# Row normalisation of the linear-attention part: two-input form, half of it in the projection, with the state rows and a spreading step re-ordered

### Which function is being tuned?

```python
x = L0_attn_hidden_states
xn = (x - mean(x)) / sqrt(var(x) + 1e-5)
# linear attention: q, k, v are rows of xn times Wq, Wk, Wv, 16 heads of 16
q, k = taylor_feature_map(q), taylor_feature_map(k)   # 1, x, squares, pairs (153 features)
kv = cumsum(k[..., None, :] * v[..., :, None], axis=2)
y = einsum('bhtD,bhtdD->bhtd', q, kv)
denom = sum(q * cumsum(k, axis=2), axis=-1) + EPS
y = (y / denom) @ Wo.T
out = x + y + two_layer_transformer(xn)
```

### Which lines change?

The row normalisation takes the reciprocal deviation as a second tensor, broadcast along the row, and not as a per-row scalar. Tiles 4 to 7 of a batch are normalised at the start of `project`, not in groups 2 and 3 of `attention`; tiles 0 to 3 stay there, two to a group, behind the third mask. The spreading is in two places: the shuffle stays ahead of the third mask, the multiplication with `keep_s` (`keep_den`) stands behind it. The copy of the key rows into `psi` is ScalarE's (`linear_rows`), with a semaphore of its own. The state rows of group 0 are built behind the third mask and not behind the second.

```diff
--- before.py
+++ after.py
@@ -141,6 +141,7 @@
         pairs_ready = sem("pairs_ready")
         ksum_ready = sem("ksum_ready")
         psi_rest = sem("psi_rest")
+        linear_ready = sem("linear_ready")
         state_ps = sem("state_ps")
         state_kept = sem("state_kept")
         turned_ps = sem("turned_ps")
@@ -379,8 +380,8 @@
                     dve.wait_ge(rstd_ready, b + 1)
                     if b >= 1:
                         dve.wait_ge(stored, 16 * (2 * b - 1))
-                v.tensor_scalar(xn[:, t, :], xs[:, t, :], mv[:, t, 0:1], rstd[:, t:t + 1],
-                                ALU.subtract, ALU.mult).then_inc(xn_ready, 1)
+                v.scalar_tensor_tensor(xn[:, t, :], xs[:, t, :], mv[:, t, 0:1], rstd[:, t:t + 1].to_broadcast([P, DIM]),
+                                       ALU.subtract, ALU.mult).then_inc(xn_ready, 1)
 
             def invert_den(b, g):
 
@@ -391,6 +392,9 @@
 
                 dve.wait_ge(den_out, 16 * (b * (GROUPS - 1) + g + 1))
                 v.stream_shuffle(den[:, :], den[:, :], [ONE[g % 2]] * 32).then_inc(spread, 1)
+
+            def keep_den(b, g):
+
                 dve.wait_ge(spread, 2 * (b * (GROUPS - 1) + g) + 1)
                 v.tensor_scalar_mul(den[:, :], den[:, :], keep_s[:, g % 2:g % 2 + 1]).then_inc(spread, 1)
 
@@ -420,6 +424,8 @@
 
             def project(b, last=None):
                 if last is not None:
+                    for t in range(TILES // 2, TILES):
+                        layer_norm(b, t)
                     for t in range(3):
                         normalise(last, t)
                 for m in range(BLOCKS // 2):
@@ -477,7 +483,6 @@
                         dve.wait_ge(state_ps, group)
                     k = krows[:, g].rearrange("p t h d -> p (t h) d")
                     squares = psi[:, :, ROW_SQUARES:ROW_SQUARES + TD]
-                    v.tensor_tensor(psi[:, :, ROW_LINEAR:ROW_LINEAR + TD], k, k, ALU.max)
                     v.reduce_sum(ksum[:, :], k, AX).then_inc(ksum_ready, 1)
                     dve.wait_ge(ksum_ready, 4 * group + 1)
                     v.tensor_scalar_add(ksum[:, :], ksum[:, :], 1.0).then_inc(ksum_ready, 1)
@@ -497,8 +502,6 @@
                         for t in range(4):
                             tile_stats(following, t)
                     mask_diagonals(g, 1)
-                    if g == 0:
-                        other_rows(0)
                     if g >= 2:
                         spread_den(b, g - 2)
                     if following is not None:
@@ -509,13 +512,14 @@
                             variances(following)
                         if g % 2 and b >= len(later):
                             scale_tables((b - len(later)) * 2 + g // 2)
-                        if g >= 2:
-                            for t in range(2):
-                                layer_norm(following, (g - 2) * TILES // 2 + t)
                     mask_diagonals(g, 2)
+                    if g >= 2:
+                        keep_den(b, g - 2)
                     if following is not None and g >= 2:
-                        for t in range(2, 4):
-                            layer_norm(following, (g - 2) * TILES // 2 + t)
+                        for t in range(2):
+                            layer_norm(following, (g - 2) * 2 + t)
+                    if g == 0:
+                        other_rows(0)
                     mask_diagonals(g, 3)
                     keep_state(g)
                     mask_diagonals(g, 4)
@@ -527,6 +531,7 @@
                         invert_den(b, g - 1)
                 add_before(GROUPS - 1, 1)
                 spread_den(b, GROUPS - 2)
+                keep_den(b, GROUPS - 2)
 
             def scale_tables(quarter):
 
@@ -642,6 +647,15 @@
                     for t in range(3, TILES):
                         copy_out(last, t)
 
+            def linear_rows(b, g):
+                if g == 0:
+                    for half in parts_out:
+                        act.wait_ge(half, 16 * (BLOCKS // 2) * (b + 1))
+                if b or g:
+                    act.wait_ge(state_ps, b * GROUPS + g)
+                a.activation(psi[:, :, ROW_LINEAR:ROW_LINEAR + TD], krows[:, g].rearrange("p t h d -> p (t h) d"), ACT.Copy)\
+                    .then_inc(linear_ready, 1)
+
             def attention(b):
                 first = b * GROUPS * AS
                 for n in range(GROUPS * NU):
@@ -656,12 +670,16 @@
                         if first + s >= AS:
                             act.wait_ge(pv_done, first + s - AS + 1)
                         a.activation(rest_w, ps[:, bank, :], ACT.Square, bias=own_s[:, P:P + 1]).then_inc(squared, 1)
+                        if n // NU + 1 < GROUPS:
+                            linear_rows(b, n // NU + 1)
                     else:
                         if pair == 0 and first + s >= RING:
                             act.wait_ge(pv_done, first + s - RING + 1)
                         w = GH * (s % RING) + 2 * pair
                         a.activation(weights[:, w:w + 2, :], ps[:, bank:bank + 2, :], ACT.Square,
                                      bias=four_s[:, :] if kind == "near" else zero_s[:, :]).then_inc(squared, 1)
+                    if n == 5:
+                        linear_rows(b, 0)
 
             project(0)
             for b in range(B - 1):
@@ -769,6 +787,7 @@
                     group, bank = b * GROUPS + g, unit_bank(n)
                     pe.wait_ge(pairs_ready, group + 1)
                     pe.wait_ge(psi_rest, group + 1)
+                    pe.wait_ge(linear_ready, group + 1)
                     for j in range(PAST):
                         for h in range(GH):
                             last = mm(ps[h * VP:(h + 1) * VP, bank, 0:FORMS], vals[:, j, g * GH + h, :], psi[:, j * GH + h, :],
```

### What does the profiler show before the change?

The page is one execution under the profiler, slowest core; times in us unless marked ns, Lnnn a source line. Parts: engine busy times, 40 slices in busy tenths (PEclk is TensorE's granted clock), DMA queues, the critical chain, the costliest instruction groups (busy, mean ns, idle before and its releaser), DMA issues.

```text
span 3517.9 us, 96731 instructions
## 1 busy us (share of the span) xinstructions
PE 3340.6 (95%) x36960; PEld 2510.5 (71%) x36960; DVE 2762.1 (79%) x8288; ACT 2507.8 (71%) x5597; POOL 1561.5 (44%) x1675
## 2 busy tenths in 40 slices
PE   7888888889699999999999999999999999999999
PEld 4454555445377888878878788788887888878877
DVE  4777777777678888888888888888888888888886
ACT  4667666666477777777777777777777777777775
POOL 4345443445334444444444444444444444444443
PEclk9999999999899999999999999999999999999999
DMA  6656666467322222222222222222222222222211
GB/s 154 127 145 136 146 142 138 102 103 141 109 61 70 62 71 68 64 70 64 68 70 61 72 65 67 71 61 72 65 64 71 65 70 68 62 73 66 69 46 42
DMA packets 289965, 293.94 MB, mean 84 GB/s; under 512 B 40960, under 2 KB 221536, under 8 KB 288992
## 3 DMA queue, kind: packets, MB, share of 16 engines
q1 hardware_dynamic: 289504, 287.74, 34.1%
HBM read 104.89 MB, written 58.73 MB: 47 GB/s over the span
## 4 chain that ended last, share of the span: by engine, by line
PE 72%; DVE 1%; POOL 0%; ACT 0%; issue 0%; DMA 0%; SPq 0%; DVEq 0%; POOLq 0%
PE f_ps L1548 18%; PE f_ps L1656 16%; PE f_ps L1668 9%; PE f_ps L1633 6%; PE f_ps L1612 4%; PE f_ps L1553 3%; PE f_ps L1575 3%; PE f_ps L1593 3%; PE f_ps L1622 2%; PE f_ps L1582 2%; PE f_ps L1661 2%; PE f_ps L1597 2%; PE f_ps L1640 1%; PE f_ps L1534 0%; DVE pr L1299 0%
## 5 line engine op out<-in xcount | busy, mean ns | idle before, releaser
L1219 POOL TENSOR_TENSOR turned<-qk,rot 128x256 f32<-128x256 f32 x512 | 406.3, 814 | 1246.0 <-ACT qk L1431 1232.4
L1548 PE MATMUL f_ps<-wqkv_s,hT 128*128 128x512 f32 x1536 | 706.4, 596 | 9.2 <-DMA hT<-xnT_dram 5.5
L1656 PEld LDWEIGHTS f_ps<-hnT,w_s 128*128 128x128 f32 x5120 | 591.7, 192 | 62.9 <-issue 59.7
L1299 DVE CUSTOM_DVE_ANT_0 pr<-f_ps,masks_s 128x192 f32<-128x192 f32 x1024 | 326.5, 356 | 358.7 <-PE f_ps L1582 356.7
L1656 PE MATMUL f_ps<-hnT,w_s 128*128 128x128 f32 x5120 | 592.6, 275 | 2.5 <-DVE hnT L1356 2.5
L1464 ACT ACTIVATE pr<-pr,nmax,rnorm 128x192 f32<-128x192 f32 x1024 | 545.1, 535 | 43.4 <-DVE nmax L1306 43.4
L1548 PEld LDWEIGHTS f_ps<-wqkv_s,hT 128*128 128x128 f32 x1536 | 277.0, 191 | 272.8 <-issue 185.9
L1316 DVE TENSOR_SCALAR pr<-pr,rsum 128x192 f32<-128x192 f32 x1024 | 446.8, 498 | 9.0
L1668 PE MATMUL f_ps<-w_s,act_u 128*128 128x256 f32 x1536 | 352.8, 380 | 0.0
L663 ACT ACTIVATE weights<-t_ps,four_s 128x1024 f32<-128x1024 f32 x320 | 324.9, 1133 | 12.3 <-PE t_ps L816 12.3
L1226 POOL TENSOR_TENSOR rnorm<-ssq,f_mhalf 128x8 f32<-128x8 f32 x128 | 255.8, 1998 | 163.5 <-DVE ssq L1276 163.5
(11 more groups left out here) (150 smaller groups left out, 6811.6 us busy)
## 6 DMA issues: line engine op xcount, KB each, us to landing
vw<-vw SPq DMA_DIRECT2D x628, 128.0 KB, 2.5
qkT<-parts_dram SPq DMA_DIRECT2D x384, 128.0 KB, 5.6
kT<-kT SPq DMA_DIRECT2D x124, 256.0 KB, 2.7
parts_dram<-shared SPq DMA_DIRECT2D x64, 384.0 KB, 2.6
xnT_dram<-xnT SPq DMA_DIRECT2D x8, 1025.0 KB, 4.6
xs<-x_dram SPq DMA_DIRECT2D x8, 1024.0 KB, 7.3
xn_dram<-xn SPq DMA_DIRECT2D x8, 1024.0 KB, 5.1
attn_dram<-ao SPq DMA_DIRECT2D x8, 1024.0 KB, 9.8
```

The costliest lines, as they stand in the source:

```text
L1219: g.tensor_tensor(turned[:, heads, f], qk[:, heads, z], sines, ALU.mult).then_inc(done, 1)
L1299: last = v.tensor_tensor_reduce(out=chances(h), in0=ps[:, SCORES[p], k * 256:k * 256 + BAND], in1=mask_of(it)[:, HALF - k * HALF:HALF - k ...
L1548: last = mm(ps[:, b, :], rows, wqkv_s[:, l, c, i * INNER:(i + 1) * INNER], start=(c == 0), stop=(c == KC - 1))
L1656: last = mm(ps[:, UP[j // 2], o:o + P], w1_s[:, l, c, half * FULL + j * P:half * FULL + j * P + P], hnT[:, c, :], start=(c == 0), stop=(c ...
```

### How fast was the old version?

| | |
|---|---|
| profiled execution, its own time | 3519.72 us |
| its span | 3517.9 us |
| PE busy | 3340.6 us (95%) |
| DVE busy | 2762.1 us (79%) |
| ACT busy | 2507.8 us (71%) |
| POOL busy | 1561.5 us (44%) |
| `xn_dram<-xn`, 1024 KB, issue to landing | 5.1 us (median of 8) |
| `xs<-x_dram`, 1024 KB, issue to landing | 7.3 us (median of 8) |

### Faster or slower?

Change in run time: -0.38%.

The changed kernel takes 3512.29 us, the median of 10 runs (3504.30 to 3519.89), beside 3523.85 us for the kernel before (10 runs, 3518.69 to 3534.30). The ratio is 0.9962, with a 95% interval of 0.9948 to 0.9976: 12 us or 0.38% faster. The profiled execution took 3512.02 us.

The account below looks back on a forecast made before the run. The prediction took the matrix engine, stopped mostly by waits for masks, to set the pace in the first part. Gains of 63 us less 10 and 3 us make 50 us, so 3473 us, range 3453 to 3497 us.

Parts of the forecast that it names:

- the third mask waits behind the normalisation, 2.77 us for two tiles: In group 2, the third mask waits behind shuffle, multiplication and two tiles of normalisation, which alone take 2.77 us.
- some 3.5 us go from ahead of that mask, and the rest finds room behind it: In groups 2 and 3, only the shuffle stays ahead of the third mask, taking some 3.5 us from ahead of it.
- a two-input operation on 256 columns takes 0.58 us, against 1.39 us a tile: In the row normalisation, a two-input operation on 256 columns takes 0.58 us, against 1.39 us a tile before.
- Group 1 takes 13.9 us and group 2, with normalisation, 18.8; groups 2 and 3 come to 14.8: In the attention, groups 2 and 3 come near 14.8 us, 4.0 us less in each; group 1 takes 13.9 us.
- Group 0 gains about 1 us a batch: In group 0, state rows stand behind the mask that is wanted sooner, which gains about 1 us.
- 10 us for ScalarE's copy, 3 us for the projection: ScalarE's copy loses 1.2 us a batch, 10 us in all; later store and load meeting the projection's transfers, 3 us.
- The feared collision of transfers: Moved store and load hold up the heads' loads in full: 12.4 us in each of seven batches, 87 us, giving 3557 us.

### Why was the prediction wrong?

The prediction said 3473 us (3453 to 3497) and 50 us gained. It was 12 us: right in direction, outside the range. In what follows, a batch has a projection and four groups (0 to 3); in each group VectorE masks five pieces of the weights, and TensorE waits for the masks.

**The main cause.** In groups 2 and 3 VectorE stands still beside GpSimd's operations on yT (the multiplication by the reciprocal denominators, and the sum of two groups), and TensorE then waits for the next mask. The change moves VectorE's work and leaves these operations in place, about 2.5 us each when nothing holds them up. With them cut from 1024 columns to 8 and nothing else changed, the changed kernel took 3464.2 us, 1.86% less than the kernel before, against 0.38% less with them whole. The same cut in the kernel before gave 3478.8 us, 1.49% less. So about 50 us of the time is this hold-up, in the one kernel (1.86 - 0.38 = 1.48%) as in the other (1.49%), but for some 2 us that GpSimd's own work takes at the end; the change itself is worth 15 us with the cut and 12 us without.

**What the waits bring with them.** After some of these waits TensorE's granted clock stood at 1.2 GHz and not 2.4 GHz for a while. Group 2 of the kernel before took 17.1 us in a batch where that did not happen and 18.8 us in one where it did, after the same wait of 3.05 us. In the changed kernel's first part 64.9 us ran at the lower clock, and 34.2 us with GpSimd's operations cut; so by an estimate from these two figures some 15 of the 50 us are the clock, which went down with the waits, and the rest are the waits themselves. In group 3 the change made the waits longer (4.23 us in place of 3.07 us in one batch) and the time at the lower clock too, 37.5 us in eight batches and not 23.9 us; as group 0 had less of it, the sum over the first part hardly changed (64.9 us, 68.3 us before). The prediction had no term for the clock. No run changes the clock alone.

**Predicted: the third mask waits behind the normalisation, 2.77 us for two tiles.** (A tile is 128 rows of the normalisation; two of them stand ahead of the third mask of group 2.) The length was read rightly and its cause was not looked for. In the kernel before, a tile took 0.41 us in the median and 2.47 us at most. The mean of 0.95 us, far above the median, held a wait that the profile books as busy time. Some 2 us of the 2.77 were a wait for GpSimd. The two tiles begin at 421.24 us, and GpSimd's multiplication in the kernel before is this:

```profile
421.41 2.45 POOL L320 TENSOR_TENSOR yT<-yT,den 128x1024 f32<-128x1024 f32 x1 [3.39 <-DVE den L395]
```

**Predicted: some 3.5 us go from ahead of that mask, and the rest finds room behind it.** This step, moving normalisation from ahead of the third mask, failed. The first half came true, TensorE no longer waits for the third mask. But the hold-up fell on the tiles behind it, and in group 3 on the next masks too. In one batch TensorE's wait for the fourth mask is 2.84 us in group 2 and 4.23 us in group 3, where it waited 3.05 and 3.07 us for the third. Over the first part the waits for masks fell only from 60.6 to 53.1 us. Groups 2 and 3 together gave 5.7 us in the trace of eight batches, where 56 us were forecast.

**Predicted: a two-input operation on 256 columns takes 0.58 us, against 1.39 us a tile.** The comparison set an operation that was hardly held up against one that was. A normalised tile takes 0.48 us in the new form when free and 0.41 us in the old, so the new form is the longer one; held up, it takes up to 2.61 us in the new form and 2.48 us in the old. With the old form put back alone the ratio to the kernel before was 0.9964, beside 0.9962. The Trainium skill, "SBUF — State Buffer", section "Who interferes with whom", says that a VectorE instruction with two inputs in SBUF contends with a GpSimd instruction that reads SBUF, that one in a two-port mode contends with GpSimd too, and that whichever comes first keeps the shared ports for its whole length. The traces agree in order and in size: a tile that came behind the start of a multiplication took up to 2.61 us in the two-input form, and where a mask began 0.17 us ahead of it, the mask took its usual 1.22 us and the multiplication grew from 2.34 to 3.30 us.

**Predicted: Group 1 takes 13.9 us and group 2, with normalisation, 18.8; groups 2 and 3 come to 14.8.** Group 1 was the wrong yardstick, as it has no multiplication on yT beside its masks, and 13.9 us was its shortest: over the eight batches it took 15.1 us on average. Of the 4.9 us between the two groups in that batch, 3.05 us were the wait and 1.7 us the lower clock. The last batch of the kernel before has no normalisation at all, and its groups 2 and 3 took 16.9 and 17.4 us. That stood in the trace. With GpSimd's operations cut in that kernel, group 3 of the last batch took 12.7 us; group 2 took 17.7 us, part of it at the lower clock and 1.4 us in a wait for the heads' loads. Without GpSimd's operations the two groups of the changed kernel averaged 16.0 and 12.6 us.

**Predicted: Group 0 gains about 1 us a batch.** The size held: group 0, whose state rows were moved behind its third mask, became 7.9 us shorter in eight batches in the trace. How it came about is less clear: TensorE's waits for masks in group 0 fell by 3.9 us, and the time at the lower clock from 21.0 to 7.9 us, which is 6.5 us of work. It was not tested by itself.

**Predicted: 10 us for ScalarE's copy, 3 us for the projection.** The copy of the key rows on VectorE or on ScalarE made no difference (ratio 0.9962 both ways, within some 7 us), though TensorE's wait for ScalarE moved by 4.4 us, so 10 us were too much. The projection became 3.4 us longer in eight batches. That is the forecast size by luck, as its reason was not the transfers: 3.1 us are seven new waits of TensorE, one a batch, for the normalised tiles, which run beside GpSimd's last multiplication of the batch; and with GpSimd's operations cut the projection took 302.1 us in the changed kernel and 302.6 us in the one before. The feared collision of transfers did not reach TensorE: the moved store lands after 5.3 us (5.1 before), the store of the turned rows after 9.2 us (4.6 before), yet TensorE's wait for the heads' loads is 5.5 us in all (7.3 before). With all eight tiles in the groups the kernel was 0.64% slower than with four of them in the projection, so this move is worth some 22 us in the changed order.

**What stays open.** Undone one at a time, two parts cost more than the whole change gains (0.64% for the tiles moved to the projection and 0.24% for the multiplication with keep_s moved behind the third mask, 0.38% for all). The intervals of some 0.15% either way don't cover that, so the parts depend on each other, or others cost time. How the multiplication with keep_s gains its 0.2%, and why the clock fell after some waits and not after others, is not shown. GpSimd's operations were only cut; no run moves them or splits them.

### What carries over to other kernels?

Before work is moved from ahead of an instruction that is waited for, look at median and largest time of that work, not at its mean. Where they differ much (here 0.41 and 2.47 us for the same instruction), look for another engine that runs at those times, as it will hold up what comes to stand in that place. If VectorE and GpSimd both work on large SBUF operands, look for each long GpSimd operation at what VectorE does in the same time, and consider moving the GpSimd operation rather than re-ordering VectorE's list (not tried here). As a yardstick for a stage take one that lacks only the part in question (here the last batch), not the fastest of its kind, and look at the granted clock in both before their difference is put down to work.

### What did the runs show of the hardware?

The hold-up is whole and goes by instruction, first come first served: a 0.48 us instruction of VectorE took up to 2.61 us behind the start of a GpSimd multiplication, and the next went on when that had ended. The wait is booked as busy time of whichever waits, in VectorE's line or in GpSimd's (2.34 us free, 3.30 us behind a mask).

GpSimd's short products, 15 in a row of some 0.5 us each, cost VectorE less at a time. In the changed kernel a mask of 1024 columns took 1.37 us in the median beside them and 1.22 us beside none, a mask of 512 columns 0.89 us and up to 1.07 us beside them and 0.68 us beside none.

TensorE's granted clock fell to 1.2 GHz in some groups after a wait of some 3 us and not in others, and a group with part of its time at that level took 1.7 us more (18.8 and 17.1 us, both with a wait of 3.05 us).
